# Graph network kernel: GpSimd paced by the landing of its own gathers, and 18 picked columns per chunk in four passes

## The edit

GpSimd no longer waits for masked picks. It counts its gathers through a pass, and after every sixth it waits until that gather has landed. The number of picked columns per chunk rises from 16 to 18 in passes 1 and 2 (tables tab1a and tab1b) and from 14 to 18 in passes 4 and 6 (tab2b and tab3b), and the number of gathered columns falls by as many; passes 0, 3 and 5 keep 20. One scratch offset in pass 4 moves to make room.

```diff
-OFF = (20, 16, 16, 20, 14, 20, 14)
+OFF = (20, 18, 18, 20, 18, 20, 18)
...
-LEAD = 4
+BURST = 6
...
                     if c >= 2:
                         pool.wait_ge(d_gbfree, NCH * k + c - 1)
                     for i in range(TC - OFF[k]):
-                        kept = i * OFF[k] // (TC - OFF[k]) - LEAD
-                        if c >= 2 and i % 5 == 0 and kept > 0:
-                            pool.wait_ge(d_keep, PICK[k].call0 + c * OFF[k] + kept)
                         o = (c % 2) * TC * 36 + i * width
                         t = c * TC + i
                         pool.indirect_dma_start(gb[:, o:o + width], None, table, at(idx[:, t:t + 1])).then_inc(l_gat[k][c % 2], 16)
+                        if (c * (TC - OFF[k]) + i) % BURST == BURST - 1:
+                            pool.wait_ge(l_gat[k][c % 2], 16 * ((c // 2) * (TC - OFF[k]) + i + 1))
...
-                o = 700 if pk.k == 3 else 520 if pk.k == 4 else 0
+                o = 700 if pk.k == 3 else 470 if pk.k == 4 else 0
```

## The program it belongs to

```python
# layer 0: weighted sum (pass 0)
out = segment_sum(x[src] * edge_probs[:, None] * weight, dst)
# layer 1: message network and GRU, two repeats (passes 1 and 2)
W = (relu(edgefeats @ fnet_w1 + fnet_b1) @ fnet_w2 + fnet_b2).reshape(-1, 16, 16)
for _ in range(2):
    m = einsum('ei,eio->eo', hx[edge_src], W)
    hx = gru_cell(segment_sum(m, edge_dst) * inv_deg[:, None], hx)
# layer 2: attention, 3 heads and then 1 head (passes 3 and 4)
e = leaky_relu(alpha_s[src] + alpha_d[dst])
p = exp(e - segment_max(e, dst)[dst])
out = segment_sum(h[src] * (p / segment_sum(p, dst)[dst])[:, :, None], dst)
# layer 3: eight relations, twice (passes 5 and 6)
for r in range(8):
    mask = edge_type == r
    out += (segment_sum(x[src] * mask[:, None], dst) / clip(segment_sum(mask, dst), 1)[:, None]) @ W[r]
```

## Baseline

| what | value |
|---|---|
| time, median of three runs | 21314.43 us |
| span of the profiled execution | 31800.5 us |
| TensorE matmul busy in the span | 21488.0 us (68%), 127,422 matmuls |
| VectorE busy | 15414.4 us (48%) |
| ScalarE busy | 3584.3 us (11%) |
| GpSimd busy | 15750.1 us (50%), 16,226 instructions |
| chain that ended last, by engine | PE 48%, issue 22%, DVE 14% |
| queue of the gathers (software DMA) | 519,104 packets, 185.62 MB, 6.0% of 16 engines |

### Profiler output for the unedited kernel

How to read it: one execution, slowest core, us unless ns; L and a number is a source line. 1 busy time by engine, 2 the same in 40 slices (tenths; PEclk the granted TensorE clock), 3 DMA queues, 4 the chain that set the end, 5 groups by cost and what they waited for, 6 DMA issues and landing times.

```text
span 31800.5 us, 351890 instructions
## 1 busy us (share of the span) xinstructions
PE 21488.0 (68%) x127422; PEld 13364.7 (42%) x127422; DVE 15414.4 (48%) x36526; ACT 3584.3 (11%) x8593; POOL 15750.1 (50%) x16226
## 2 busy tenths in 40 slices
PE   4556646777756777756777667777577776777775
PEld 3344434444434444434444322222355555333332
DVE  4445445555545555544666543333344444333333
ACT  4455540000000000000000000000000000000000
POOL 4444444455444454444555555555445555455555
PEclk7677767777767777767888768888677777788887
DMA  3233322222212222213343322222233332122221
GB/s 113 79 87 92 92 74 67 67 67 68 67 46 67 66 69 67 68 44 90 113 116 114 97 51 75 74 74 74 59 95 97 98 98 81 53 55 56 56 56 45
DMA packets 1305712, 2406.07 MB, mean 76 GB/s; under 512 B 382697, under 2 KB 723386, under 8 KB 1295546
## 3 DMA queue, kind: packets, MB, share of 16 engines
q1 hardware_dynamic: 782948, 2196.52, 21.0%
q0 software_dynamic: 519104, 185.62, 6.0%
q10 hardware_dynamic: 1942, 1.42, 0.0%
HBM read 1733.07 MB, written 649.10 MB: 75 GB/s over the span
## 4 chain that ended last, share of the span: by engine, by line
PE 48%; issue 22%; DVE 14%; another core or an unknown queue 12%; DVEq 3%; POOL 0%; DMA 0%; ACT 0%; ACTq 0%; SPq 0%; POOLq 0%
PE psB L783 39%; PE psB L853 5%; DVE Sb L1294 3%; DVE xT L1176 2%; DVE prod L1337 2%; DVE arena L1148 2%; DVE prod L1341 1%; PE psA L813 1%; PE psA L841 1%; PE psB L919 1%; DVEq L1181 1%; DVEq L1205 1%; DVEq L1291 1%; DVE sub L1182 0%
## 5 line engine op out<-in xcount | busy, mean ns | idle before, releaser
L783 PE MATMUL psB<-xp,arena 128*128 128x238 bf16 x56728 | 7979.5, 295 | 4349.2 <-issue 3861.1
L783 PEld LDWEIGHTS psB<-xp,arena 128*128 128x128 fp8e3 x56728 | 5867.4, 107 | 6606.0 <-issue 5591.0
L783 PE MATMUL psB<-ext,arena 128*128 128x308 bf16 (+1 forms) x19712 | 3888.8, 350 | 1441.0 <-issue 1359.8
L555 POOL DMA_INDIRECT gb<-tab3b,typi x2356 | 2263.0, 961 | 2335.8 <-DVE xT L1176 1460.6
L555 POOL DMA_INDIRECT gb<-tab1b,srci x2232 | 2233.7, 1001 | 2359.6 <-DVE xT L1176 1067.7
L555 POOL DMA_INDIRECT gb<-tab1a,srci x2232 | 2236.9, 1002 | 2303.8 <-DVE xT L1176 1072.5
L783 PEld LDWEIGHTS psB<-ext,arena 128*128 128x128 fp8e3 x19712 | 1991.2, 102 | 3279.9 <-issue 1940.6
L555 POOL DMA_INDIRECT gb<-tab2b,srci x2356 | 2228.7, 946 | 1887.0 <-DVE xT L1176 1124.0
L555 POOL DMA_INDIRECT gb<-in_x,srci x1984 | 1888.4, 952 | 2403.5 <-DVE xT L1176 1728.6
L555 POOL DMA_INDIRECT gb<-tab3a,typi x1984 | 1972.1, 994 | 2108.5 <-DVE xT L1176 1274.5
L853 PE MATMUL psB<-w2as,hid 64*128 64x256 f32 x12896 | 2361.3, 456 | 766.5 <-issue 442.1
(11 more groups left out here) (339 smaller groups left out, 20659.9 us busy)
## 6 DMA issues: line engine op xcount, KB each, us to landing
arena<-oh_d SPq DMA_DIRECT2D x2110, 448.0 KB
hid<-oh_d SPq DMA_DIRECT2D x700, 448.0 KB
oh_d<-arena SPq DMA_DIRECT2D x620, 448.0 KB
ext<-oh_d SPq DMA_DIRECT2D x290, 448.0 KB
S2a<-Sb SPq DMA_DIRECT2D x62, 1404.0 KB
S2b<-Sb SPq DMA_DIRECT2D x62, 884.0 KB
ext<-in_attrT SPq DMA_DIRECT2D x404, 128.0 KB
S3a<-Sb SPq DMA_DIRECT2D x62, 832.0 KB
```

The costliest lines, as they stand in the source:

```text
L555: pool.indirect_dma_start(gb[:, o:o + width], None, table, at(idx[:, t:t + 1])).then_inc(l_gat[k][c % 2], 16)
L783: m = pe.matmul(psB[b][:, o:o + pk.width], pk.onehot(n)[:, g, u * P:(u + 1) * P], pk.part(g).bitcast(BF16), start=g == 0, stop=g == PG - 1)
```

## Measured

Slower: a run takes 19.3% more time than it did.

The changed kernel takes 25434 us (median of four runs, 25423 to 25455) against 21315 us for the kernel before (21314 to 21329): 4119 us more, a ratio of 1.193 with a 95% interval of 1.1916 to 1.1949. The span of its profiled execution is 25441 us, the same as its timed runs, so unlike the profile before this one can be read directly.

What follows compares the result with a forecast made beforehand. The prediction took GpSimd to bound nearly every pass: 744 fewer gathers save 0.93 ms, 2397 landing waits add 2.64 ms, net +1.7 ms on 21.3 ms, perhaps some tenths more from TensorE; forecast 23000 us, range 20900 to 24300 us.

Steps and rivals of the forecast that it cites:

- The direction: Whole kernel: slower by over 0.2%, chance 0.75, from a net +1.7 ms on GpSimd.
- the bound of nearly every pass: Timed runs of the kernel before: GpSimd sets nearly every pass, TensorE close behind; pass 4 has 47.5 against 42.8 us per chunk.
- The price of a wait: On GpSimd: 2397 added landing waits, none hidden, at 1.1 us each as for its own store, 2.64 ms.
- The saving of 0.93 ms from 744 gathers: On GpSimd: the change removes 744 gathers at 1.25 us each, 0.93 ms.
- some tenths of a millisecond: Passes 4 and 6: two more pairs per chunk on TensorE, 55 us against GpSimd's 49 in pass 4, may add this much.
- The way to the other side: Costly pick waits, gathers under 1.25 us, room on TensorE: landing waits fall into slack, about 20700 us; faster by over 0.2%: 0.22.

## Looking back

### Why the prediction was wrong

The main cause: after every sixth gather GpSimd now stands idle until that gather has landed, 2.30 us on average where the usual gap is 0.3 us, and in five of the seven passes the gathers set the pace or become the bound through it. With the picks changed alone the kernel took 22479 us, so the landing waits, put in place of the waits for picks, cost 25434 - 22479 = 2955 us of the 4119 us. The rest is the picks, which alone cost 1147 us: with 18 columns TensorE is busy throughout passes 4 and 6. With a landing wait after every twelfth gather in place of every sixth, the kernel took 23672 us, 1.76 ms less.

**The direction was right, mainly for the reason given.** The prediction said that GpSimd is the bound of nearly every pass and cannot hide a wait for its own gather. With the landing waits alone the kernel took 26431 us, 5.10 ms more than before, of 5.34 ms by which its trace counts GpSimd's waits above the usual gaps: nearly all of it shows in the time. That GpSimd was the bound of nearly every pass before is more than the runs show: with the picks changed alone gathers filled passes 3 and 5 only, and pass 0 took 2910 us for 2480 us of gathers.

**The price of a wait was the term that failed.** It was put at 1.1 us, from GpSimd's wait for one small store between passes (1.4 us less 0.3 us), 2.64 ms in all. Measured, a landing exposed 2.30 us, 2.0 us above the usual gap, and 2394 of them (the count starts anew in each pass) make 4.8 ms. That store was a single one, between two passes, and in the kernel after such a store waits 1.4 to 1.9 us with no other transfer running; the gathers land in passes that move 82 to 127 GB/s in all, and single waits reach 7.7 us. The trace of the kernel after shows where the size comes from. In 675 of its 2360 waits the core's other transfers took under 5% of the 16 DMA engines' time between the start of that gather and the start of the next; there GpSimd sat idle for 1.64 us, not far above the 1.4 us of the store. In the 132 waits beside which they took over 60%, it was 4.29 us. So the price was nearly that of a quiet moment, and most of what it lacked goes with the other transfers. That they cause it is argued from this one trace; no run changed them alone.

The Trainium skill, DMA: Bandwidth & Descriptors, section "Anatomy of one DMA — SWDGE (gpsimd) path", gives a fixed cost of about 2.0 us to a DMA issued by GpSimd, most of it the confirmation at its end; an estimate by that page for a gather of 8 KB is 2.0 us + 8192 / 436000 us = 2.02 us. This trace comes near it only where the other transfers are nearly idle, at about 2.3 us from the start of the issue; its mean is about 2.9 us (0.94 us of issue and 2.0 us after it). The Trainium skill's Perfetto Trace Analysis, section "DMA Instruction — SWDGE (GPSIMD)", says that the recorded end of such an instruction is the end of its descriptors, not of its data; this trace agrees, with a record of 0.94 us and a landing about 2.3 us after its start even in those quiet moments.

**The saving of 0.93 ms from 744 gathers was credited everywhere, and was not there to be had on the kernel before.** With the picks changed alone the kernel became 1147 us slower. Passes 4 and 6 then took 3314 and 3663 us, with TensorE busy for 3309 and 3662 us of them. The prediction had the sum for pass 4 in it (55 us per chunk; measured 3314 / 62 = 53.5 us) but called it "some tenths of a millisecond" and put it outside the sum. Pass 6, which it did not work out, is longer (59 us per chunk). Passes 1 and 2 take about 2.92 ms each there, nearly full of TensorE. Beside landing waits, which make GpSimd the bound, a saving was there: with these and the old picks the kernel took 26431 us, 997 us more than with 18 columns.

**That TensorE absorbs some waits was half seen.** In passes 4 and 6 the landing waits cost nothing: with them left out there the kernel stayed at 25518 us. So about 1.4 ms of the 5.4 ms of waiting is free. The right price put into the same sum gives 21.31 - 0.93 + 4.8 = 25.2 ms, near the measured time. That nearness is in part luck, since two errors of the sum pull against each other: it counts landing waits that hide behind TensorE in passes 4 and 6, and it leaves out how far TensorE lengthens these passes.

**The way to the other side did not open.** It needed TensorE to have room and the landing waits to fall into slack. TensorE had no room in passes 4 and 6, and it was mostly there that the waits found slack. A gather was not cheaper without the stretched profile either, still 0.94 + 0.30 us. The waits for picks were much smaller than the profile before made them look: with the picks changed alone, GpSimd waited 1.94 ms for masked picks, 1.77 ms of it in passes 4 and 6 which TensorE filled anyway, against 8.9 ms in the stretched profile before. For the timed runs of the kernel before there is only an estimate: 21.3 ms, less 18.9 ms of gathers and the 1.7 ms outside the passes with the picks changed alone, leaves 0.7 ms for waits of every kind.

### What to carry to other kernels

An engine that issues small transfers back to back, and sets the pace, should not wait for the one it has just issued: every such wait exposes a whole landing, here 2.0 us against 1.25 us for a gather, so one wait in six adds a quarter to the engine's time. Price a wait on a landing from a transfer of the same kind beside the same other transfers, not from one that runs alone. When work moves from one engine to another, compute the bound of every pass for both engines and take the larger in each pass; a sum over the whole kernel credits savings in passes where the receiving engine is already full.

### What the runs showed of the hardware that was not expected

The wait for a landing was almost independent of how many gathers had been issued since the last: 2.30 us after six, 2.37 us after twelve. In quiet moments (the other transfers under 5% of the DMA engines' time) it was 1.62 to 1.65 us in each of the seven passes of the kernel after, although a gather carries 8 KB in passes 0, 1, 2 and 6 and 18 KB in pass 4. Half of all waits stayed below 2.0 us, and the mean is raised by those beside other transfers: 2.6 us where these took 20 to 60% of the engines' time, 4.29 us above 60%. The mean traffic of a whole pass tells less. It fits at the two ends, 653.3 / 332 = 1.97 us in pass 6 (82 GB/s in all) and 890.8 / 330 = 2.70 us in pass 3 (127 GB/s), but with the landing waits alone pass 1 had 2.61 us at 81 GB/s.

The profiled execution of the kernel before was 49% longer than its timed runs, with TensorE's picks idle for 7.1 ms at "issue"; the profiled executions of the changed kernel and of the four experiments were within 0.1% of their timed runs. What stretched that one is open. Its single durations (0.95 us for a gather, 6.11 us for 28 matmuls of pass 4) held in the kernel after and with the picks changed alone, its waits and lengths of passes did not.

TensorE's granted clock was 1.00, the 2.4 GHz level throughout, in the two passes that it fills, and 0.84 to 0.90, a mean between the levels of 1.2 and 2.4 GHz, in the five passes where it waited, for VectorE in four of them and for loads of one-hot matrices in pass 3. With the picks changed alone those five had 0.94 to 0.98; with the landing waits alone passes 4 and 6, which TensorE then did not fill, had 0.87 and 0.91. The lower clock goes with the waiting. It is not what makes the five passes long, since at that clock TensorE was busy for 58 to 85% of them.
